# Splitting the 125-partition read-backs and the final store of a two-layer mixture-of-experts kernel into transfers of 112 and 13 partitions

## The chip, the core and the metric

The kernel runs on one core of one Trainium2 chip. The metric is device time in microseconds of that core, the median of several executions. The core has a matrix engine (PE), a vector engine (DVE), a scalar engine (ACT), GpSimd (POOL) and a sync engine (SP) that here only issues transfers; 16 DMA engines move the data, whichever engine issued the transfer.

## What is computed

Input x is 8 batches of 512 x 375 numbers. After a DCT and a projection there are 8 x 375 = 3000 tokens of 256 numbers, which go through two layers, each with an attention part and a mixture of experts. Cut to the parts that the change touches:

```python
# layer 0, experts: 16 experts, 4 chosen for each token
h1 = einsum('td,eid->tei', xf, w1);  h3 = einsum('td,eid->tei', xf, w3)
y  = einsum('tei,edi,te->td', silu(h1) * h3, w2, comb)   # comb: weights of the 4 chosen
h  = h + (y + shared_expert(xf))
# layer 1, attention: a linear scan over the 375 tokens of a batch, then a layer norm
h  = h + attn1(layernorm(h))
# layer 1, experts: 8 experts, 2 chosen for each token
out_e  = einsum('etf,efd->etd', silu(flat @ w1_e) * (flat @ w3_e), w2_e)
routed = einsum('te,etd->td', gates, out_e)              # gates: weights of the 2 chosen
h  = h + 0.5 * shared + 0.5 * routed
```

## The kernel before

A token tile is 125 tokens (`P = 125`), one token to a partition; a batch of 375 tokens is 3 tiles (`TB = 3`) and there are 24 tiles in all (`TT`). The hidden state `Hs` (tensor `hidden`) stays in on-chip memory as 125 partitions x 24 tiles x 256 floats.

The program is a sequence of phases with a barrier of all engines between them. Both expert parts work alike: GpSimd sends each token's row to a slot of its expert in DRAM, the slots are computed one after the other, and each result row is sent to DRAM (`ys0_dram`, `ys_dram`, both called `expert_results` in the profile) at the place (choice k, token). Then the rows have to come back to the tokens. These read-backs, and the store of the output, are what the change touches. All of them are issued by SP in the order of its program.

**Layer 0** (phase between barriers 5 and 6). `load_back0(b)`, lines 458 to 460, reads the results of batch b: four transfers, one for each choice k, of 125 partitions x 3 tiles x 256 floats (375 KB, 375 rows of 1 KB) into the one buffer `back0` (called `arena` in the profile). Batch 0 is issued right behind barrier 5, followed by the weights of the next attention (lines 463 to 466). Batch b, from 1 to 7, waits until GpSimd has summed batch b-1 (`summed0`), since the buffer is the same.

All engines then walk over the batches with `walk_lagged`: in step n an engine does the first stage of batch n, the second of batch n-1, and so on to the sixth of batch n-5. In a step each engine runs its stages in the fixed order of its function `attend1`:

- ACT: the decay of channel half 0 for batch b2 (lines 1013 and 1016), the copy of the transposed tile of batch b5 (line 932), then the wait for `back0_ready` and twelve scalings of batch b0 by the gate weights (line 1028), then the decay of half 1 for b2 (line 1013 again), the copy of b1, and the square roots of the layer norms.
- GpSimd: after the scalings of b0, two additions (lines 1181 and 1183) that sum the four choices; the second one raises `summed0`, on which SP's next four transfers wait.
- DVE: norms of b5 and b1, decay of b2 (lines 1553 to 1562), output of b3, decay half 1 of b2, then `combine(b0)`, which adds the sum to the hidden state (line 1531).
- PE: projections (line 803), output products (line 820) and transposes (line 535).

**Layer 1** (behind barrier 8, the end of the program). Lines 516 to 520: eight transfers of 125 partitions x 6 tiles x 256 floats (750 KB, 750 rows of 1 KB), for four quarters q and two choices k. DVE waits for both of a quarter (`back{q}`, line 1663) and adds 12 scaled tiles to `Hs` (line 1666). SP, after having issued all eight, waits quarter by quarter for `summed` and stores 750 KB of the output (lines 522 to 524), then waits for the four stores.

A completed transfer raises its semaphore by 16, so the waits count 16 for each transfer.

Of the kernel before, what the change touches and what calls it, by code (L numbers as in the profile page):

```python
# [12 lines left out]
B, L, N = 8, 512, 375  # L13
D, DK = 256, 64
P = 125
TB = N // P
TT = B * TB
LC = L // 128
# [8 lines left out]
GT = 4  # L27
GN = GT * P
NG = TT // GT
TOPK0, TOPK1 = 4, 2  # L30
# [56 lines left out]
def build(nc, x, dct, tok_w, tok_b, tok_alpha, w_in, b_in, w_out, b_out, sincos, mask, ident_in,  # L87
# [3 lines left out]
    with ctx:  # L91
        def sb(name, shape):
            return ctx.enter_context(nc.sbuf_tensor(name, shape, F32))

        def sem(name):
            return ctx.enter_context(nc.semaphore(name))
# [3 lines left out]

        scores0 = bank[0][0:P, 0:TT * E0]
        scores1 = bank[7][0:P, D:D + TT * E1]


        Hs = sb("hidden", [P, TT, D])
        XN = sb("normed", [P, TT, RW])
        XT = sb("normed_T", [128, DC, B * N])
        ident = sb("ident", [128, 128])
        stage = sb("norm_stage", [P, 2, TB, D])

        stats, mean_var, deviation, inverse = (
            [sb(f"{name}{i}", [P, TB, *dims]) for i in range(2)]
            for name, dims in (("stats", [6]), ("mean_var", [2]), ("std", []), ("inverse_std", [])))

        stats4 = sb("own_stats", [P, TB, 6])
        mean_var4 = sb("own_mean_var", [P, TB, 2])
        deviation4 = sb("own_std", [P, TB])
        inverse4 = sb("own_inverse_std", [P, TB])
# [133 lines left out]
        back0 = a.take(P, TOPK0, TB, D)  # L252
# [28 lines left out]
        back = a.take(P, TOPK1, TT, D)  # L281
# [5 lines left out]
        def s(name):  # L287
            if name not in S:
                S[name] = sem(name)
            return S[name]  # L290
# [98 lines left out]
        def _(sp):  # L389
# [66 lines left out]
            y0 = ys0_dram.rearrange("(k t p) d -> p k t d", k=TOPK0, p=P)  # L456

            def load_back0(b):
                for k in range(TOPK0):
                    sp.dma_start(back0[:, k], y0[:, k, bass.ds(b * TB, TB), :]).then_inc(s("back0_ready"), 16)  # L460

            load_back0(0)
            sp.dma_start(lraw, l1_w).then_inc(s("load_l1"), 16)
            sp.dma_start(lwo, l1_wo).then_inc(s("load_l1"), 16)
            sp.dma_start(l1w[:, :, 0, :], l1_wk).then_inc(s("load_l1"), 16)
            sp.dma_start(bbeta, l1_b_beta).then_inc(s("load_l1"), 16)
            with sp.Fori(1, B) as b:

                wait_apart(sp, s("summed0"), b, s("unused"))
                load_back0(b)  # L470
# [45 lines left out]
            yv = ys_dram.rearrange("(k t p) d -> p k t d", k=TOPK1, p=P)  # L516
            for q in range(4):
                for k in range(TOPK1):
                    sp.dma_start(back[:, k, q * 6:(q + 1) * 6, :], yv[:, k, q * 6:(q + 1) * 6, :])\  # L519
                        .then_inc(s(f"back{q}"), 16)  # L520
            ov = out.rearrange("(t p) d -> p t d", p=P)
            for q in range(4):
                sp.wait_ge(s("summed"), q + 1)
                sp.dma_start(ov[:, q * 6:(q + 1) * 6, :], Hs[:, q * 6:(q + 1) * 6, :]).then_inc(s("stored"), 16)
            sp.wait_ge(s("stored"), 64)

        @block.tensor
        def _(pe):
# [392 lines left out]
        def _(act):  # L921
            def deviations(k, b):

                act.wait_ge(*in_norm("var_ready", k, b + 1))
                act.activation(deviation[k // 3][:, :], mean_var[k // 3][:, :, 1], ACT.Sqrt, bias=eps[:, 0:1])\
                    .then_inc(norm_sem("sd_ready", k), 1)

            def copy_batch(k, b):

                act.wait_ge(*in_norm("turned", k, b + 2))  # L930
                for c in range(DC):
                    ins = act.activation(XT[:, c, bass.ds(b * N, N)], bank[4 + c][:, 0:N], ACT.Copy)  # L932
                ins.then_inc(norm_sem("xt_ready", k), 1)
# [76 lines left out]
            def decay(b, c):  # L1010
                act.wait_ge(s("l1_made1"), DC * b + c + 1)
                act.wait_ge(s("u_made"), DC * b + c + 1)
                act.activation(vsb[:, c, :], bank[1][:, 0:N], ACT.Copy).then_inc(s("vs_ready"), 1)
                act.wait_ge(s("l1_made2"), DC * b + c + 1)
                act.wait_ge(s("scanned"), DC * b + c + 1)
                act.activation(bet[:, c, :], bank[2][:, 0:N], ACT.Sigmoid, bias=bbeta[:, c:c + 1])\
                    .then_inc(s("beta_ready"), 1)

            def attend1(b0, b1, b2, b3, b4, b5):
                if b2 is not None:  # L1020
                    decay(b2, 0)
                if b5 is not None:
                    copy_batch(3, b5)
                if b0 is not None:
                    act.wait_ge(s("back0_ready"), (b0 + 1) * (16 * TOPK0))
                    for k in range(TOPK0):
                        for t in range(TB):
                            ins = act.activation(back0[:, k, t, :], back0[:, k, t, :], ACT.Copy,  # L1028
                                                 scale=gate_k0[:, k, bass.ds(b0 * TB + t, 1)])
                    ins.then_inc(s("scaled0"), 1)  # L1030
                if b2 is not None:
                    decay(b2, 1)
                if b1 is not None:
                    copy_batch(2, b1)

                if b3 is not None:
                    act.wait_ge(s("var4_ready"), b3 + 1)
                    act.activation(deviation4[:, :], mean_var4[:, :, 1], ACT.Sqrt, bias=eps[:, 0:1])\
                        .then_inc(s("sd4_ready"), 1)
                if b4 is not None:  # L1040
                    deviations(3, b4)
                if b0 is not None:
                    deviations(2, b0)

            walk_lagged(act, attend1)
            barrier(act, 6)
            act.wait_ge(s("gate1_made"), 1)
# [183 lines left out]
        def _(v):  # L1231
# [428 lines left out]
            barrier(v, 8)  # L1660

            for q in range(4):
                v.wait_ge(s(f"back{q}"), 32)
                for k in range(TOPK1):
                    for t in range(6 * q, 6 * q + 6):
                        ins = v.scalar_tensor_tensor(Hs[:, t, :], back[:, k, t, :], gate_k[:, k, t:t + 1], Hs[:, t, :],
                                                     ALU.mult, ALU.add)
                    chain(ins)
                v.sem_inc(s("summed"), 1)
# [74 lines left out]
```

## Time and profile before

| | us |
|---|---|
| median of 3 runs | 2921.36 |
| lowest, highest | 2915.18, 2921.79 |
| profiled execution, span from first to last instruction | 2925.8 |
| of it, the walk of layer 0's results and layer 1's attention (barrier 5 to barrier 6) | 284 (1639 to 1923) |
| of it, read-back, sum and store at the end | 79.8 (2846.0 to 2925.8) |

No other time is listed for the profiled execution than its span; it lies 4.4 us (0.15%) above the median.

The profile is one execution. Engine times say how long instructions ran; "SPq" is SP's queue, where an issuing instruction is held as long as it cannot hand its work on. The chain of waits is followed back from the last instruction: each piece is what the next one waited for. The DMA share of a window is the mean busy share of the 16 DMA engines.

### The profile page before, as it was taken

To read this page: it belongs to the slowest core of one execution; us is meant where nothing else is said; L and a number is where in the kernel's file an instruction comes from. 1 tells how busy PE (TensorE), PEld (TensorE's weight loads), DVE (VectorE), ACT (ScalarE), POOL (GpSimd) and SP (SyncE) were. 2 spreads that over 40 slices of the span, in tenths; PEclk is the share of its full clock that TensorE was granted. 3 is DMA by queue.
4 is the path that set the end of the run, shared out by engine and by line. 5 is a ranking of instruction groups with operands and counts; after the bars stand their busy time and mean duration, and the time that the engine had idled before them with its cause. 6 is when DMAs were issued, how large, how long until landed. Compare 5 with 4: busy or idle time off the path is not lost.

```text
span 2925.8 us, 38476 instructions
## 1 busy us (share of the span) xinstructions
PE 2214.4 (76%) x10689; PEld 1729.8 (59%) x10690; DVE 1178.0 (40%) x3544; ACT 688.3 (24%) x1707; POOL 637.5 (22%) x849
## 2 busy tenths in 40 slices
PE   7000798999999998430788256789999999999970
PEld 6000576777777776420566134546668888888860
DVE  4000575777777776710344247841111111111112
ACT  1000233334334433100233134311111212112110
POOL 0000221222222221176444234316000101010100
PEclk9555899999999999575899677889999999999995
DMA  4745551000000000042344211113014444444413
GB/s 155 73 58 59 59 60 26 1 0 0 0 0 0 0 1 11 18 151 75 109 126 120 79 57 51 63 43 88 0 54 180 170 179 168 171 173 164 172 63 118
DMA packets 112896, 226.60 MB, mean 77 GB/s; under 512 B 22133, under 2 KB 92801, under 8 KB 104371
## 3 DMA queue, kind: packets, MB, share of 16 engines
q1 hardware_dynamic: 86176, 188.60, 24.0%
q0 software_dynamic: 26640, 37.13, 4.1%
q8 instruction: 27, 0.44, 0.1%
q14 instruction: 53, 0.43, 0.0%
HBM read 185.51 MB, written 66.49 MB: 86 GB/s over the span
## 4 chain that ended last, share of the span: by engine, by line
PE 39%; POOL 5%; DMA 5%; DVE 3%; issue 3%; SPq 2%; POOLq 1%; ACT 1%; PEldq 0%; PEld 0%; DVEq 0%; ACTq 0%
PE bank L889 15%; PE bank L899 7%; PE bank L681 5%; DMA arena<-expert_results 4%; PE bank L772 4%; POOL expert_rows L1149 3%; PE bank L694 3%; PE bank L787 1%; POOLq L306 1%; SPq L519 1%; ACT arena L1028 1%; PE bank L764 1%; SPq L460 1%; POOL arena L1181 1%; PE bank L554 1%
## 5 line engine op out<-in xcount | busy, mean ns | idle before, releaser
L585 PE MATMUL bank<-arena 128*125 128x384 f32 (+1 forms) x768 | 289.6, 501 | 238.3 <-POOL arena L1110 235.1
L889 PE MATMUL bank<-arena 128*128 128x256 f32 x1984 | 435.2, 380 | 0.8 <-issue 0.8
L889 PEld LDWEIGHTS bank<-arena 128*128 128x128 f32 x1984 | 375.7, 191 | 51.3 <-issue 1.2
L1653 DVE TENSOR_TENSOR arena<-bank,arena 128x256 f32<-128x256 f32 x248 | 105.4, 425 | 550.8 <-ACT arena L1061 550.8
L585 PEld LDWEIGHTS bank<-arena 128*125 128x125 f32 x768 | 132.0, 191 | 293.6 <-issue 241.7
L959 ACT ACTIVATE arena<-bank 125x125 f32<-125x125 f32 (+2 forms) x384 | 145.4, 379 | 478.8 <-PE bank L613 478.3
L622 PEld LDWEIGHTS bank<-arena 125*125 125x125 f32 x1536 | 223.4, 189 | 51.5 <-DVE normed L1334 8.5
L604 PE MATMUL bank<-arena 128*125 128x125 f32 (+2 forms) x768 | 228.4, 379 | 2.0 <-DVE arena L1318 1.6
L1116 POOL TENSOR_TENSOR arena<-arena 125x128 f32<-125x128 f32 x192 | 89.0, 463 | 630.3 <-DVE arena L1310 630.3
L899 PE MATMUL bank<-arena 128*128 128x256 f32 x992 | 219.2, 379 | 1.0 <-issue 1.0
L622 PE MATMUL bank<-arena 125*125 125x65 f32 (+1 forms) x1536 | 212.5, 261 | 6.5 <-DVE normed L1334 6.5
L899 PEld LDWEIGHTS bank<-arena 128*128 128x128 f32 x992 | 188.4, 190 | 26.9 <-issue 1.4
L1300 DVE TENSOR_TENSOR arena<-bank,normed 125x128 f32<-125x128 f32 (+1 forms) x192 | 56.0, 292 | 365.5 <-PE bank L585 364.0
L681 PE MATMUL bank<-normed_T,arena 128*128 (+1 forms) x432 | 188.1, 597 | 19.0 <-DVEq L306 17.3
L953 ACT ACTIVATE arena<-arena 125x125 f32<-125x125 f32 (+2 forms) x384 | 190.8, 497 | 14.7 <-DVE arena L1325 13.2
L1215 POOL DMA_INDIRECT expert_results<-arena,place x62 | 60.5, 976 | 597.3 <-ACT arena L1067 587.8
L1149 POOL DMA_INDIRECT expert_rows<-normed,row_of_choice x144 | 171.5, 1191 | 54.3 <-issue 52.1
L1325 DVE CUSTOM_DVE_ANT_0 arena<-bank,arena 125x125 f32<-125x125 f32 (+2 forms) x384 | 158.4, 413 | 34.1 <-issue 29.8
L1061 ACT ACTIVATE arena<-bank 128x256 f32<-128x256 f32 x248 | 95.0, 383 | 325.6 <-PE bank L889 325.6
L764 PE MATMUL bank<-ident,arena 128*128 128x128 f32 x218 | 44.1, 285 | 149.7 <-DMA arena<-expert_rows 131.8
L613 PE MATMUL bank<-ident,arena 125*125 125x125 f32 x768 | 152.0, 279 | 6.7 <-issue 5.4
L803 PE MATMUL bank<-normed_T,arena 128*128 128x375 f32 (+1 forms) x256 | 112.1, 594 | 59.4 <-ACT normed_T L932 34.3
(156 smaller groups left out, 3173.2 us busy)
## 6 DMA issues: line engine op xcount, KB each, us to landing
arena<-ffn_w_dram SPq DMA_DIRECT2D x31, 2048.0 KB, 7.8
arena<-ffn_w_dram SPq DMA_DIRECT2D x31, 1024.0 KB, 4.9
expert_rows<-empty_row_dram SPq DMA_DIRECT2D x1, 14006.5 KB, 252.8
arena<-expert_rows SPq DMA_DIRECT2D x109, 128.5 KB, 2.1
arena<-expert_results SPq DMA_DIRECT2D x32, 375.0 KB
expert_rows<-empty_row_dram SPq DMA_DIRECT2D x1, 7967.0 KB, 386.3
arena<-expert_rows SPq DMA_DIRECT2D x31, 257.0 KB, 3.2
arena<-ffn_w_dram SPq DMA_DIRECT2D x1, 6144.0 KB, 23.5
```

The source lines that it names most:

```text
L585: m = pe.matmul(bank[(w.par + t) % 2][0:P, 0:UW], xtb[:, c, t * P:(t + 1) * P], win[:, c, bass.ds(w.hp * UW, UW)], start=(c == 0), stop=(c ...
L604: pe.matmul(bank[4 + g % 2][0:P, 0:(qt + 1) * P], qT[:, w.par, h, qt * P:(qt + 1) * P], kT[:, w.par, 0:(qt + 1) * P], start=True, stop=Tru ...
L613: m = pe.transpose(bank[6][0:P, j * P:(j + 1) * P], pr[:, w.par, h, o:o + P], ident[0:P, 0:P])
L622: m = pe.matmul(bank[7][0:P, g * (HD + 1):(g + 1) * (HD + 1)], ptT[:, g % 2, j * P:(j + 1) * P], vv[:, bass.ds(w.hp, 1), j, h, :].rearrang ...
L681: m = pe.matmul(bank[bk + r][:, 0:GN], w(i, c, f), XT[:, c, bass.ds((2 * gg + j) * GN, GN)], start=(c == 0), stop=(c == DC - 1))
L772: m = pe.matmul(bank[2 + i % 2][0:SR0, 0:2 * F0].rearrange("p (w n) -> p w n", w=2), rowsT0[:, i % 2, c, :], w0[:, bass.ds(up_expert, 1), ...
L889: m = pe.matmul(bank[f % 2][:, q * SR:(q + 1) * SR], w(i, c, f), xsT[:, i, c, :], start=(c == 0), stop=(c == DC - 1))
L899: m = pe.matmul(bank[4 + 2 * i + a_][:, 0:D], shid[:, i, f, a_ * 128:(a_ + 1) * 128], w1_2(i, f), start=(f == 0), stop=(f == FC1 - 1))
L953: act.activation(pr[:, w.par, h, o:o + wd], sm[:, g % 2, 0:wd], ACT.Exp, bias=nmax[:, g % 2:g % 2 + 1], scale=-1.0).then_inc(s("exped"), 1)
L959: act.activation(ptT[:, g % 2, 0:wd], bank[6][0:P, 0:wd], ACT.Copy).then_inc(s("ptT_ready"), 1)
L1149: pool.indirect_dma_start(out=rows_dram, out_offset=bass.IndirectOffsetOnAxis(ap=places[:, k, t:t + 1], axis=0), in_=XN[:, t, :], in_offse ...
L1325: v.tensor_tensor_reduce(sm[:, g % 2, 0:wd], bank[4 + g % 2][0:P, 0:wd], mk[:, 3 * P - wd:3 * P], -SCALE, BIG, ALU.add, ALU.min, nmax[:, g ...
```

## The change

Each of the three transfers is cut along the partitions into two, of partitions 0 to 111 and 112 to 124. The number of bytes and of rows is the same; the number of transfers doubles: 32 become 64 in layer 0, 8 become 16 in the read-back of layer 1, and 4 become 8 in the store. The waits count accordingly. Nothing is moved in the order of any engine.

```diff
+PARTS = ((0, 112), (112, P))
 def load_back0(b):
     for k in range(TOPK0):
-        sp.dma_start(back0[:, k], y0[:, k, bass.ds(b * TB, TB), :]).then_inc(s("back0_ready"), 16)
+        for lo, hi in PARTS:
+            sp.dma_start(back0[lo:hi, k], y0[lo:hi, k, bass.ds(b * TB, TB), :]).then_inc(s("back0_ready"), 16)
...
 for q in range(4):
     for k in range(TOPK1):
-        sp.dma_start(back[:, k, q * 6:(q + 1) * 6, :], yv[:, k, q * 6:(q + 1) * 6, :])\
-            .then_inc(s(f"back{q}"), 16)
+        for lo, hi in PARTS:
+            sp.dma_start(back[lo:hi, k, q * 6:(q + 1) * 6, :], yv[lo:hi, k, q * 6:(q + 1) * 6, :])\
+                .then_inc(s(f"back{q}"), 16)
...
     sp.wait_ge(s("summed"), q + 1)
-    sp.dma_start(ov[:, q * 6:(q + 1) * 6, :], Hs[:, q * 6:(q + 1) * 6, :]).then_inc(s("stored"), 16)
-sp.wait_ge(s("stored"), 64)
+    for lo, hi in PARTS:
+        sp.dma_start(ov[lo:hi, q * 6:(q + 1) * 6, :], Hs[lo:hi, q * 6:(q + 1) * 6, :]).then_inc(s("stored"), 16)
+sp.wait_ge(s("stored"), 4 * 16 * len(PARTS))
...
-act.wait_ge(s("back0_ready"), (b0 + 1) * (16 * TOPK0))
+act.wait_ge(s("back0_ready"), (b0 + 1) * (16 * TOPK0 * len(PARTS)))
...
-v.wait_ge(s(f"back{q}"), 32)
+v.wait_ge(s(f"back{q}"), 16 * TOPK1 * len(PARTS))
```

## Rows read from the trace of the kernel before

**Rows 1.** Tile expert_results, who waited for it: line, us in total, times
```profile
  ACT arena L1028: 84.5, 8
  DVE hidden L1666: 55.1, 4
```

**Rows 2.** Chain of waits, end of the program: start us, us, what
```profile
2846.00 0.33 SPq L519
...
2849.42 6.36 SPq L519
...
2881.77 18.28 DMA arena<-expert_results
```

**Rows 3.** Timelines of DVE and SP, same stretch: start, us, what, [idle before]
```profile
2861.18 4.96 DVE L1666 SCALAR_TENSOR_TENSOR hidden<-arena,gate_of_choice,hidden 125x256 f32<-125x256 f32 x12 [31.10 <-DMA arena<-expert_results]
...
2888.26 25.49 SPq L524 DMA_DIRECT2D result_dram<-hidden  x4
```

**Rows 4.** Windows: length, engines' busy times, PE clock, DMA share, GB/s
```profile
1240.00:1260.00 20.00, 19.80 (x55) 10.50 (x53) 6.73 (x14) 4.91 (x6) 15.80 (x14) 0.91 1.02 380
...
2849.00:2897.00 48.00, 0.00 (x0) 0.00 (x0) 14.78 (x36) 0.00 (x0) 0.00 (x0) 0.50 0.34 121
2899.00:2924.00 25.00, 0.00 (x0) 0.00 (x0) 4.93 (x12) 0.00 (x0) 0.00 (x0) 0.50 0.34 121
```

**Rows 5.** DMA issues of the page: transfer, count, KB each, median us to landing
```profile
arena<-expert_rows SPq DMA_DIRECT2D x109, 128.5 KB, 2.1
...
arena<-x_dram SPq DMA_DIRECT2D x8, 750.0 KB, 4.5
```

**Rows 6.** Chain of waits, one batch of layer 0's read-back: start us, us, what
```profile
1681.40 4.90 ACT arena L1028 x12
...
1690.10 1.82 POOL arena L1183
...
1692.15 0.27 SPq L460
1692.60 0.38 SPq L460
1693.16 2.35 SPq L460
1695.70 11.44 DMA arena<-expert_results
```

**Rows 7.** Timelines of SP, ACT and POOL: first batch, and the fifth (b = 4)
```profile
1639.32 6.21 SPq L460 DMA_DIRECT2D arena<-expert_results  x4
...
1655.73 4.89 ACT L1028 ACTIVATE arena<-arena,gate_of_choice 125x256 f32<-125x256 f32 x12 [30.73 <-DMA arena<-expert_results]
...
1742.04 2.22 POOL L1183 TENSOR_TENSOR arena<-arena 125x768 f32<-125x768 f32 x1 [0.18 <-POOL arena L1181]
...
1749.84 0.57 ACT L1016 ACTIVATE arena<-bank,arena 128x375 f32<-128x375 f32 x1
...
1761.00 4.89 ACT L1028 ACTIVATE arena<-arena,gate_of_choice 125x256 f32<-125x256 f32 x12 [10.59 <-DMA arena<-expert_results]
```

**Rows 8.** Timeline, ACT and PE around the scalings of batches 5 and 7
```profile
1783.54 0.86 ACT L932 ACTIVATE normed_T<-bank 128x375 f32 x2 [3.93 <-PE bank L535]
...
1784.54 5.25 PE L803 MATMUL bank<-normed_T,arena 128*128 x8 [1.15 <-DVE arena L1553]
...
1786.97 4.89 ACT L1028 ACTIVATE arena<-arena,gate_of_choice 125x256 f32<-125x256 f32 x12 [2.58 <-DMA arena<-expert_results]
...
1791.77 0.46 ACT L1013 ACTIVATE arena<-bank 128x375 f32<-128x375 f32 x1
...
1836.70 0.86 ACT L932 ACTIVATE normed_T<-bank 128x375 f32 x2 [3.45 <-PE bank L535]
...
1837.96 5.37 PE L803 MATMUL bank<-normed_T,arena 128*128 x8 [1.40 <-DVE arena L1553]
...
1848.43 0.46 ACT L1013 ACTIVATE arena<-bank 128x375 f32<-128x375 f32 x1
```

## The prediction

> **What bounds the kernel now.** Over the whole program the matrix engine and the expert weights set most of the time, and the change touches neither. What it touches lies in two stretches, so I read first who waits for the read-back rows at all, then those two stretches. ACT stood still 84.5 us in eight waits for them in layer 0, and DVE 55.1 us in four waits at the end [rows 1]. That is an upper limit for a gain on the reads; the store comes on top.
>
> The end first. From 2846.00 the chain is nothing but SP's queue at line 519, at 6.36 us a transfer, and then the DMA itself [rows 2]. DVE gets its first quarter at 2861.18, which is 15.18 = 2 x 6.36 + 2.46 us after the first issue, its last when the last read lands at 2881.77 + 18.28 = 2900.05 [rows 2], and works 4.96 us on each of the four [rows 3]; between them it waits for data. The four stores take 25.49 us of issue, again 6.37 each [rows 3]. Twelve transfers at 6.36 are 76.3 us of the 79.8 us from 2846.0 to the end of the span at 2925.8: the stretch is one unbroken row of transfers, and the remaining 3.5 us are the start of the first and the arrival of the last.
>
> Why 6.36 us for 750 KB? The DMA share there is 0.34 at 121 GB/s, in the read and in the store alike, whereas a load into 128 partitions (line 432's expert weights, with GpSimd's sends beside it) runs at share 1.02 and 380 GB/s [rows 4]. So the engines in use are about as fast in both cases (121/0.34 = 356, 380/1.02 = 373 GB/s for all sixteen), but with 125 partitions only about 5 of 16 work. With five engines each has 25 partitions x 6 rows = 150 rows, and 6.36 us / 150 = 42.4 ns a row of 1 KB.
>
> Layer 0 has the same pace. A batch goes in a ring: ACT scales (4.90 us), GpSimd adds twice and is done at 1690.10 + 1.82 = 1691.92, SP issues the next batch at 1692.15, and the DMA ends at 1695.70 + 11.44 = 1707.14 [rows 6]. Those 15.0 us are four transfers of 75 x 42.4 ns = 3.18 us, 12.7 together, and 2.3 us until the first starts and the last lands. For batches 0 to 4 this ring is the longest thing in a step.
>
> **What the change does, part by part.**
>
> *Spreading.* No row shows a transfer of 112 or of 13 partitions; the neighbours are 125 (share 0.34) and 128 (1.02) [rows 4]. An even division explains both: 125 rows go evenly to 5 engines at most, 128 to 16. By the same inference 112 = 16 x 7 goes to 16 engines and 13 to 13. The busiest engine then has 7 + 1 = 8 partitions instead of 25. The other end for the 112 is that it stays at five; for the 13, that one engine takes it all. I take 16 and 13, since 112 shares the factor with 128, and keep the other ends as rivals. [...]
>
> *Pace.* At 42.4 ns a row a pair of the end takes 8 x 6 x 42.4 = 2.04 us instead of 6.36, a pair of layer 0 8 x 3 x 42.4 = 1.02 instead of 3.18. The bound from the other side: the x loads (750 KB, 512 rows on 128 partitions) land in 4.5 us, a 128.5 KB transfer of 128 rows in 2.1 [rows 5], so 621 KB or 384 rows more cost 2.4 us. Taken by bytes that is 265 GB/s, 2.9 us a pair at the end; taken by rows it is 6.25 ns, 4.7 us a pair. I take 2.04, because share and rate of rows 4 are so near to proportional.
>
> *The end of the program.* First quarter on DVE: 2846.0 + 2 x 2.04 + 2.46 = 2852.5. A quarter of data arrives every 4.08 us, DVE needs 4.96, so **DVE becomes the bound**: 4 x 4.96 + 0.3 = 20.1, ready at 2872.6. Sixteen loads are issued by then: they need 8 x 2.04 = 16.3 us, until 2862, and stores 0 to 2 follow beside DVE's work. Left over is the last store, 2.04 us, and the 3.5 us of start and arrival: 2878.1 instead of 2925.8. Gain **47.7 us**. If stores spread worse than loads (no row has a 16-engine store of such rows) they still go at least as fast as now: 2857.5 + 4 x 6.37 + 3.5 = 2886.5, 8 us less gain.
>
> *Layer 0, batches 0 to 4.* Data: 4 x 1.02 + 2.3 = 6.4 us from first issue to landing. SP now issues eight transfers; undisturbed issues start 0.45 and 0.56 us apart [rows 6], so the eighth starts 3.5 us after the first and lands about 2.1 us later plus its own issue, near 6.0. Both are close, so I take 6.8, one issue more than 6.4, against 15.0: 8.2 us a batch. In batch 0 it is 16.4 (1655.73 - 1639.32) and the same 8.2 goes. Batch 4 takes 16.74 us from the end of line 1183 (1744.26) to the scaling at 1761.00; ACT's earlier work ends at 1750.41, 6.15 us after 1744.26 [rows 7], so the new landing at 7.0 is still the later one: 9.7. Sum 4 x 8.2 + 9.7 = **42.5 us**.
>
> *Layer 0, batches 5 to 7.* Here the walk is full and **the cover is gone sooner**. ACT must first copy the transposed tile of batch b5 (line 932, ends at 1784.40), so the scaling can begin only there instead of at 1786.97, and ends at 1789.29. The next decay (line 1013) needs PE's products, which end at 1789.79; it can start at about 1789.8 instead of 1791.77 [rows 8]. DVE, which waits for that copy, gets 2.0 us, not 8. For batch 7 the same: line 932 ends at 1837.56, plus 4.89 is 1842.45; PE ends at 1843.33, against 1848.43 [rows 8]: 5.0 us. Batch 6 has the same pattern and lies between the two; I take the mean, 3.5. Sum **10.5 us**; the further transfers land early and gain nothing.
>
> *Extra issues and waits.* 44 more transfers. In layer 0 SP has nothing else to issue in the walk but the weights behind batch 0 and batch 7, both needed much later. Counted above; nothing more.
>
> *Sum.* 47.7 + 42.5 + 10.5 = 100.7 us. Against the profiled execution: 2925.8 - 100.7 = 2825.1. That execution lies 4.4 us above the median of the runs, so the time is 2921.4 - 100.7 = **2820.7 us**. Bounds inside this case: with 6.0 in place of 6.8 in five batches and 2.1 in place of 3.5 at the last store, 5 us more gain, 2815; with the byte rate of 265 GB/s a batch needs 8.5 instead of 6.8 (8.5 us in five batches) and the end 4.9 more, 2834. Runs scatter by some 4 us to the lowest and highest shown, and batches 5 to 7 hang on how DVE and GpSimd fall beside each other: 2806 to 2838.
>
> **The rivals.**
>
> *Rows have a price of their own.* If what limits a well-spread transfer is not bytes but the making of rows, at 6.25 ns, a pair takes 4.7 us at the end and 2.35 in layer 0. The end: 8 x 4.7 + 2.46 + 4.96 + 4.7 + 3.5 = 53.2 instead of 79.8, gain 26.6. Layer 0: 9.4 + 2.3 + 0.4 = 12.1 against 15.0, 2.9 us in four batches, 4.4 in batch 4, and 10.5 less about 2 in the last three: 24.5. Together 51, time 2870. For it: the x loads. Against: their 2.4 us fits bytes as well.
>
> *The 13 partitions go to one engine.* It then has 7 + 13 partitions, 60 rows in layer 0 (2.54 us a pair) and 120 at the end (5.09). Gain 4 x 0.64 = 2.6 in each of eight batches and 12 x 1.27 at the end, 35 us in all: 2886. Against: with 125 partitions the hardware does not fall to one engine either.
>
> *Nothing changes.* The two parts share the same engines and run one behind the other, so a pair takes what one transfer took, 6.36 and 3.18: 2921. Against: share 0.34 leaves two thirds of the engines free. [...]
>
> *Slower: SP's queue is the limit.* The 6.36 us are booked on SP's queue [rows 2]. If SP itself needs them, row by row, then the pair keeps 6.36 and each further transfer adds its issue of about 0.5 us: 32 in layer 0 make 16 us, 12 at the end 5: 2942. It decides if a pair of the end takes longer than 6.36 us. Against: the first transfer of the end, with the same 750 rows, leaves SP after 0.33 us [rows 2]; only those behind it are held.
>
> **How the numbers follow.** Chances: the forecast 0.82, rows with their own price 0.08, 13 on one engine 0.04, nothing 0.03, slower 0.03. About 0.3% (9 us) is what a measurement of this kernel can tell from no change. Faster: 0.82 + 0.08 + 0.04 = 0.94; same 0.03; slower 0.03. The time is the forecast's, 2821. The range takes in the forecast's own bounds and goes part of the way to the first rival, since a price per row may be smaller than the one reckoned: 2806 to 2850.
>
> **What would show it.** In the windows of the end the DMA share should rise from 0.34 towards 1 while loads run, the pairs of SP's queue should start about 2 us apart, DVE's four blocks should follow each other without gaps and the span should end about 32 us after the first issue. In layer 0 the scalings of batches 1 to 4 should follow each other every 17.5 to 18 us instead of 25.7 (1681.40 to 1707.14 in rows 6), those of 5 to 7 every 23.5 to 24, with DVE hardly idle. A share that stays near 0.34 would refute the spreading; a share near 0.5 with pairs of 4.7 us the pace; a walk that stays at 26 us in batches 1 to 4 the ring.

## The result and the profile after

The changed kernel takes 2831.91 us (median; 2829.47 to 2834.1) against 2921.45 before: a ratio of 0.9707, 95% interval 0.9689 to 0.9725, or 89.5 us by the medians. Forecast were 2821 and a range of 2806 to 2850. The direction and the two places were right; the gain is some 11 us smaller than the 100.7 reckoned, or 13 us by the stretches below.

Profiles of this kernel differ by several microseconds before the first changed transfer (its issue comes at 1639.32 in the profile before, at 1631.47 in the one after, and at 1613 to 1625 in the later ones). So gains are taken from stretches that begin and end at the same instruction. SP's queue gives their borders (start us, us, what). First, from the kernel before, the first issue behind barrier 6:

```profile
1923.23 0.28 SPq L474 DMA_DIRECT2D arena<-earlier_dram  x1
```

and from the changed kernel:

```profile
1631.47 3.48 SPq L462 DMA_DIRECT2D arena<-expert_results  x8
...
1868.14 0.29 SPq L476 DMA_DIRECT2D arena<-earlier_dram  x1
...
2790.53 20.60 SPq L522 DMA_DIRECT2D arena<-expert_results  x16
```

Layer 0, from the first read issue to the first issue behind barrier 6: 1868.14 - 1631.47 = 236.7 us, against 1923.23 - 1639.32 = 283.9 before. The end, from the first read issue to the end of the span at 2829.7: 39.2, against 79.8. The stretch between took 922.4, before 922.8. So layer 0 gave 47.2 us (forecast 53.0) and the end 40.6 (forecast 47.7).

The waits for the read-backs, which [rows 1] had at 84.5 and 55.1 us (line, us, times):

```profile
  ACT arena L1032: 37.1, 5
  DVE hidden L1670: 30.4, 4
```

ACT now waits in five batches instead of eight: in batches 5 to 7 the data is there first. At the end DVE still waits four times. Its timeline, to be read against [rows 3]:

```profile
2799.93 4.96 DVE L1670 SCALAR_TENSOR_TENSOR hidden<-arena,gate_of_choice,hidden 125x256 f32<-125x256 f32 x12 [25.32 <-DMA arena<-expert_results]
2806.68 4.96 DVE L1670 SCALAR_TENSOR_TENSOR hidden<-arena,gate_of_choice,hidden 125x256 f32<-125x256 f32 x12 [1.78 <-DMA arena<-expert_results]
2814.21 4.96 DVE L1670 SCALAR_TENSOR_TENSOR hidden<-arena,gate_of_choice,hidden 125x256 f32<-125x256 f32 x12 [2.56 <-DMA arena<-expert_results]
2819.89 4.96 DVE L1670 SCALAR_TENSOR_TENSOR hidden<-arena,gate_of_choice,hidden 125x256 f32<-125x256 f32 x12 [0.72 <-DMA arena<-expert_results]
```

The gaps (1.78, 2.56 and 0.72 us, each ended by the DMA) say that the reads still set the pace, not DVE as forecast. The windows of the same stretch (columns as in [rows 4]: the last two are DMA share and GB/s), reads alone first, then stores alone:

```profile
2794.00:2810.00 16.00, 0.00 (x0) 0.00 (x0) 8.21 (x21) 0.00 (x0) 0.00 (x0) 0.50 1.13 227
...
2821.00:2824.00 3.00, 0.00 (x0) 0.00 (x0) 2.96 (x9) 0.00 (x0) 0.00 (x0) 0.50 0.98 345
```

The share rose from 0.34 to 1.13, as spreading would have it. The number of small packets says it more directly. This is the whole end, before (2846 to 2926) and after (2790 to 2830):

```profile
DMA packets 9061, 9.22 MB, mean 115 GB/s; under 512 B 60, under 2 KB 9060, under 8 KB 9060
...
DMA packets 9349, 9.23 MB, mean 231 GB/s; under 512 B 348, under 2 KB 9348, under 8 KB 9348
```

Both have 9000 rows. Beside them stand 60 small packets before, which is 5 for each of 12 transfers, and 348 after, which is 16 + 13 for each of 12 pairs. In layer 0 their number rises by 768, which is 32 x (29 - 5). That an engine moves one such packet for each transfer in which it takes part is inferred from these fits.

But all engines busy move 227 GB/s, not 380, so a pair of 768,000 bytes takes 3.38 us instead of the 2.04 reckoned. The stores, cut in the same way, reach 345 GB/s.

One batch of layer 0, in the chain of waits, against [rows 6] (the eight issues are 0.50 us apart):

```profile
1670.55 0.32 SPq L462
1671.05 0.32 SPq L462
...
1674.06 4.63 DMA arena<-expert_results
```

From first issue to landing it takes 1678.69 - 1670.55 = 8.1 us; it was 15.0, and 6.8 were forecast.

### The profile page after: what moved, and what is told of

The parts are those of the page before. It is cut to its first block, busy times and chain, and to the rows that moved or that the text cites. A ratio compares the mean times of both kernels' runs of the same rounds, so it can differ in the third digit from the quotient of the medians.

```text
span 2829.7 us, 38576 instructions
## 1 busy us (share of the span) xinstructions
PE 2205.4 (78%) x10689; PEld 1726.4 (61%) x10690; DVE 1171.1 (41%) x3544; ACT 688.5 (24%) x1707; POOL 637.6 (23%) x849
## 4 chain that ended last, share of the span: by engine, by line
PE 41%; DVE 5%; POOL 4%; issue 3%; DMA 2%; POOLq 1%; SPq 1%; ACT 1%; DVEq 0%; PEldq 0%; PEld 0%; ACTq 0%
PE bank L893 15%; PE bank L903 8%; PE bank L685 6%; PE bank L776 4%; POOL expert_rows L1153 3%; PE bank L698 3%; PE bank L791 2%; POOLq L307 1%; PE bank L807 1%; DMA arena<-expert_results 1%; PE bank L768 1%; DVE norm_stage L1260 1%; PE bank L558 1%; ACT arena L1032 1%; SPq L522 1%
## 5 line engine op out<-in xcount | busy, mean ns | idle before, releaser
L685 PEld LDWEIGHTS bank<-normed_T,arena 128*128 128x128 f32 x432 | 83.7, 195 | 119.4 <-issue 98.1
```

The source lines that it names most:

```text
L685: m = pe.matmul(bank[bk + r][:, 0:GN], w(i, c, f), XT[:, c, bass.ds((2 * gg + j) * GN, GN)], start=(c == 0), stop=(c == DC - 1))
```

## The experiments

The open question was why sixteen busy engines read at 227 GB/s. Three theories: the **cut** (which partitions an engine writes), the **DRAM** side (sixteen engines fetching rows of 1 KB that lie 125 KB apart), and the **small part** (the transfer of 13). All edits are against the changed kernel. In all later runs the kernel before took 2903 to 2904 us instead of 2921; each ratio is against the runs of the kernel before that were made beside it. The kernels without a ratio (near_rows, only112, only13, only120 and spread13) put other or fewer rows into the buffer, so they do not compute the result; each ran once, and only its stretches are read.

### Another cut: 120 and 5

```diff
-PARTS = ((0, 112), (112, P))
+PARTS = ((0, 120), (120, P))
```

> The changed kernel with the cut at partition 120 instead of 112: parts of 120 and 5. The changed kernel spread its reads (DMA share 1.10 at the end) but each pair took 3.36 us there ((2819.86 - 2790.53 - 2.46) / 8) instead of the 2.04 reckoned, and a batch of layer 0 took 8.1 us from first issue to landing instead of 6.4. [...] Theory DRAM: sixteen engines that fetch rows of 1 KB from addresses 125 KB apart get no more than some 230 GB/s, whatever the cut. It expects 3.3 to 3.5 us a pair and 2830 to 2836 us. Theory small part: the short transfer between the long ones is what costs; with 5 instead of 13 rows it expects a little less than 3.36, about 3.0, and 2827 us.

The store is cut at 120 too, since it uses the same `PARTS`. Measured: ratio 0.9731 (0.9715 to 0.9747); the end took 45.3 us, layer 0 240.6. Reads at the end:

```profile
2790.00:2812.00 22.00, 0.00 (x0) 0.00 (x0) 9.86 (x24) 0.00 (x0) 0.00 (x0) 0.50 1.06 198
```

198 GB/s is 3.9 us a pair, worse than 3.38. Blocks of eight partitions instead of seven did not help, and a smaller small part did not either: both the theory of the cut, in the form in which I had it (by my estimate, blocks of eight would be the faster ones), and that of the small part missed. The DRAM theory missed too, by less. That the pace moved with the cut at all speaks for the writing side.

### One transfer of 128 partitions

```diff
-back0 = a.take(P, TOPK0, TB, D)
+back0_all = a.take(128, TOPK0, TB, D);  back0 = back0_all[0:P]      # back likewise
-y0 = ys0_dram.rearrange("(k t p) d -> p k t d", k=TOPK0, p=P)
+y0 = bass.AP(ys0_dram.tensor, 0, [[D, 128], [TT * P * D, TOPK0], [P * D, TT], [1, D]])   # yv likewise
-for lo, hi in PARTS: ...
+sp.dma_start(back0_all[:, k], y0[:, k, bass.ds(b * TB, TB), :]).then_inc(s("back0_ready"), 16)
...   # waits; DRAM tensors three rows longer, filled by two small transfers at the start
```

> The changed kernel with the reads of both layers as one transfer each, of 128 partitions instead of 125: partitions 125 to 127 get the next three rows, which nobody uses, and the tensors in DRAM have three rows more, filled once at the start. The store stays cut at 112. [...] Theory DRAM: 3.4 us a transfer at the end, a little under 8 us a batch, about 2830 us. [...]

Measured: ratio 0.9677 (0.9661 to 0.9693); the end 32.3 us, layer 0 230.4. The reads, and DVE's timeline behind them:

```profile
2780.00:2793.00 13.00, 0.00 (x0) 0.00 (x0) 8.53 (x21) 0.00 (x0) 0.00 (x0) 0.50 1.10 352
```

```profile
2784.25 4.96 DVE L1672 SCALAR_TENSOR_TENSOR hidden<-arena,gate_of_choice,hidden 125x256 f32<-125x256 f32 x12 [23.07 <-DMA arena<-expert_results]
2789.36 15.18 DVE L1672 SCALAR_TENSOR_TENSOR hidden<-arena,gate_of_choice,hidden 125x256 f32<-125x256 f32 x36 [0.15 <-DVE hidden L1672]
```

The share is about the same (1.10) but 352 GB/s go through, 786,432 bytes in 2.23 us, and DVE runs its last 36 additions in one piece: here it is the bound, as the forecast had it for the changed kernel. The rows come from the same DRAM addresses plus three, so the DRAM theory is out.

### The same number of rows from nearby addresses

```diff
-yv = ys_dram.rearrange("(k t p) d -> p k t d", k=TOPK1, p=P)
+yv = ys_dram.rearrange("(k p t) d -> p k t d", k=TOPK1, p=P)
...
-yv[lo:hi, k, q * 6:(q + 1) * 6, :]
+yv[lo:hi, k, bass.DynSlice(q % 2 + 12 * (q // 2), 6, 2), :]       # back likewise
```

> The changed kernel, but the reads at the end take other rows of DRAM: each partition's rows lie 2 KB apart within its own 24 KB instead of 125 KB apart; as many rows, of 1 KB, into the same places of the on-chip memory. So the rows are not those of the tokens, and the output is not the reference's. Theory DRAM: the pace depends on where the rows lie, so a pair takes clearly less than 3.36 us, 2.0 to 2.6, and the stretch at the end 32 to 34 us instead of 39.2. Theories cut and small part: the pace is made on the writing side or by the issue, so it stays at 3.2 to 3.5 us a pair and the stretch at 39 us.

Measured: the end 37.8 us, and in the reads

```profile
2776.00:2792.00 16.00, 0.00 (x0) 0.00 (x0) 8.11 (x20) 0.00 (x0) 0.00 (x0) 0.50 1.12 240
```

which is 3.2 us a pair. The unchanged reads gave 227 GB/s in the first profile and, in a window that begins as far behind the first issue as this one, 241 in that of undo_layer0, below. Where the rows lie in DRAM makes no difference that shows, which speaks against the DRAM theory from the other side.

### The long part without the small one, and the small one without the long

only112 leaves out the transfers of 13 in the reads at the end, only13 those of 112, only120 has one transfer of 120 partitions and no second part.

```diff
 for k in range(TOPK1):
-    for lo, hi in PARTS:
-        sp.dma_start(back[lo:hi, k, q * 6:(q + 1) * 6, :], yv[lo:hi, k, q * 6:(q + 1) * 6, :])...
+    sp.dma_start(back[0:112, k, q * 6:(q + 1) * 6, :], yv[0:112, k, q * 6:(q + 1) * 6, :])...   # or 112:P, or 0:120
```

> The changed kernel without the transfers of 13 partitions in the reads at the end; those 13 partitions keep old contents there, so part of the output is wrong. Layer 0 and the store as in the changed kernel. Theory small part: eight transfers of 42 rows an engine at 42.4 ns, 1.8 to 2.0 us each; the reads are over some 17 us after the first issue instead of 29.3. Theories cut and DRAM: in proportion to the rows, 672/750 x 3.36 = 3.0 us each, and the reads over after about 26.5 us.

> The changed kernel whose reads at the end are the eight transfers of 13 partitions alone (the rest keeps old contents, so the output is wrong). It measures the small part by itself. [...] Theory small transfer: if it is a price of a transfer rather than of the place, it shows as DMA engines idle between transfers, with issues 0.35 to 0.5 us apart, and the reads over after some 6 us.

> The changed kernel whose reads at the end are of partitions 0 to 119 alone; the last five partitions keep old contents there, so part of the output is wrong. With parts of 112 alone the DMAs moved 274 to 310 GB/s (2.4 us a transfer), with transfers of 128 partitions 348 to 352 (2.25 us), with 112 and 13 about 232 (3.36 us a pair), with 120 and 5 about 201 (near 4 us a pair). [...] Theory small part alone: the long part is fast, 330 to 350 GB/s, 2.1 to 2.25 us, and the stretch 32 to 33 us, DVE being the bound.

Reads of only112, then of only13 (the middle of its short stretch), then of only120:

```profile
2781.00:2793.00 12.00, 0.00 (x0) 0.00 (x0) 6.78 (x17) 0.00 (x0) 0.00 (x0) 0.50 1.12 289
```

```profile
2777.00:2782.00 5.00, 0.00 (x0) 0.00 (x0) 3.04 (x8) 0.00 (x0) 0.00 (x0) 0.50 0.95 83
```

```profile
2781.00:2796.00 15.00, 0.00 (x0) 0.00 (x0) 6.20 (x16) 0.00 (x0) 0.00 (x0) 0.50 1.06 206
```

| transfer | bytes | GB/s | us each | if 42.4 ns a row held |
|---|---|---|---|---|
| 112 partitions | 688,128 | 289 | 2.38 | 42 rows, 1.78 |
| 13 partitions | 79,872 | 83 | 0.96 | 6 rows, 0.25 |
| sum | 768,000 | | 3.34 | 2.04 |
| pair in the changed kernel | 768,000 | 227 | 3.38 | 2.04 |
| 120 partitions | 737,280 | 206 | 3.58 | 48 rows, 2.04 |
| 128 partitions | 786,432 | 352 | 2.23 | 48 rows, 2.04 |

The two parts by themselves add up to the pair, so hardly anything is lost or won between them. Each part is slow in its own right: of the 1.3 us a pair that the forecast lacks, 0.6 are in the long part and 0.7 in the small one. only112 expected neither number well: 1.8 to 2.0 for one theory, 3.0 for the others, 2.38 measured. In only13 the engines are busy all the time (share 0.95, at 83 GB/s and 0.96 us a transfer), so the small part's price is not a pause between transfers.

only120 was to tell whether a long part of fifteen blocks of eight is fast by itself. If the small part alone cost, it should run at 330 to 350 GB/s, 2.1 to 2.25 us; measured were 206 and 3.58, and the end took 41.4 us. So this long part is slow with no small one behind it. It fits cut120 as well: 3.58 for its long part leaves 0.3 of 3.9 for the five, whose own time was not measured.

The question behind these runs and the next was whether the pace hangs on which partitions are written together. The rates differ with them: 352 GB/s for 128, 289 for 112, 206 for 120, 83 for the 13 from 112 on. The runs show the order and the rates; by what mechanism the place would set them was not shown. The time of one row goes the same way. Share times 16 engines times 1024 bytes, divided by the rate, is the mean time that one row is in transfer on its engine: 46 ns before the change (0.34 at 121 GB/s), 51 with 128 partitions, 63 with 112, 84 with 120 and 188 with 13. The last two are 1.8 and about four times 46.

### The small part to other partitions

```diff
-sp.dma_start(back[112:P, k, q * 6:(q + 1) * 6, :], yv[112:P, k, q * 6:(q + 1) * 6, :])...
+sp.dma_start(aside(2 * q + k), yv[112:P, k, q * 6:(q + 1) * 6, :])...   # unused memory, partitions 0:117:9
```

> The changed kernel, but in the reads at the end the 13 rows per tile go to partitions 0, 9, 18 to 108 of unused memory instead of 112 to 124 (those keep old contents, so part of the output is wrong). Same number of transfers, rows and engines, other places. [...] Theory small transfer: a second transfer costs the engines about 0.9 us whatever its place: 3.2 to 3.4 us a pair, 230 to 240 GB/s and a stretch of 39 us as in the changed kernel.

Measured: the end 37.4 us, and

```profile
2775.00:2790.00 15.00, 0.00 (x0) 0.00 (x0) 8.01 (x20) 0.00 (x0) 0.00 (x0) 0.50 1.12 256
```

3.0 us a pair (768,000 bytes at 256 GB/s), under the 3.2 to 3.4 of a price that does not depend on the place. The other places saved 0.2 to 0.4 us (from 3.2 us at 241 GB/s, 3.38 at 227), but of the small part's 0.96 us some 0.6 stay even where its rows lie nine partitions apart. Six rows at 42.4 ns are 0.25 of these; what the rest is, is open. That it comes from meeting the long part's writes is a guess that was not tried.

### One part undone

```diff
-for lo, hi in PARTS:
-    sp.dma_start(back0[lo:hi, k], y0[lo:hi, k, bass.ds(b * TB, TB), :]).then_inc(s("back0_ready"), 16)
+sp.dma_start(back0[:, k], y0[:, k, bass.ds(b * TB, TB), :]).then_inc(s("back0_ready"), 16)
...   # ACT's wait counts accordingly
```

> The changed kernel with layer 0's reads as before, one transfer of 125 partitions; only the reads and the store at the end are cut. If the two stretches add up independently, layer 0's stretch from the first read issue to the first issue behind barrier 6 is back at 284 us instead of 236.7, the end stays at 39.2, and the time is 47 us above the changed kernel: 40.6 us or 1.4% under the kernel before. If the cut in layer 0 also moved something in the end or the reverse, the two differ from that by more than 2 us.

Measured: ratio 0.985 (0.9832 to 0.9868), 43.1 us under the kernel before by the medians; the end 39.1 us and layer 0 281.3. The end gives what it gave in the full change (39.2), so the cut in layer 0 does not change it. Layer 0 is back within 2.6 us of 283.9, a little more than the 2 us that had been allowed; the 2.6 us are spread over the batches, and their cause is open.

### The changed kernel and read128 on one chip

> The changed kernel once more, on the same chip as the next run, since the first comparison of the changed kernel and that of read128 ran on different chips (the kernel before took 2921 and 2904 us there). Expected: the same ratio to the kernel before, 0.969 to 0.973, and the stretch from the first read issue at the end to the end of the span 39 us, that of layer 0 about 237 us.

> The kernel read128 again (reads of 128 partitions in one transfer, the store cut at 112), beside the changed kernel. By the profiles it saves 39.2 - 32.3 = 6.9 us at the end and 236.7 - 230.4 = 6.3 us in layer 0 against the changed kernel and pays for two small transfers at the start, up to 3 us: expected 10 to 13 us, 0.35 to 0.45%, under the changed kernel. If the gain at the end is given back elsewhere, the two are within 0.2% of each other.

Measured: the changed kernel 2813.19 us, ratio 0.9689 (0.9671 to 0.9706); read128 2807.24 us, ratio 0.9668 (0.965 to 0.9686). By stretches read128 is 38.4 - 32.3 = 6.1 us shorter at the end and 236.9 - 231.5 = 5.4 in layer 0, a little less than the 6.9 and 6.3 expected. By whole runs it is 6.0 us (0.2%) lower in the median, not the 10 to 13 us expected. The intervals of the two ratios overlap, but all five of its runs (at most 2811.48) lie below all five of the changed kernel (at least 2811.94). So read128 is the better one, in both stretches and in whole time, by less than the stretches promise. Where the other 5.5 us go is open: the runs of one kernel differ by up to 10 us, and what read128 pays for its two transfers at the start does not show as a price of its own.

## Why the prediction was right, and where it was off

- **What bounds the kernel** held: five busy engines of sixteen. The share went from 0.34 to 1.13 when the rows were cut evenly, and the small packets count five engines a transfer before and 16 and 13 after. The counts of other cuts follow the same rule: in cut120 there are 240, which is 15 + 5 for each of 12 pairs, and in the reads of only13 there are 104, which is 8 x 13.
- **Spreading** to 16 engines held, and with it the direction (0.9707). The even division that the prediction inferred from the shares of 125 and 128 partitions agrees with those counts: 5 engines for 125 partitions, 16 for 112, 15 for 120, 13 for 13 and 5 for 5. In one thing the rival of no change is borne out: the two parts take as long together as one behind the other, 2.38 + 0.96 for 3.38.
- **Pace** is the step that failed. The prediction took 42.4 ns a row as a property of the engine, and believed in it because five engines with 1 KB rows into 125 partitions and sixteen with 3 KB rows into 128 had nearly the same rate for their share (121 GB/s at 0.34, 380 at 1.02). With parts of 112 and 13 it is 2.38 us for 42 rows and 0.96 us for 6. The bound that it gave by bytes, 2.9 us, was too low; the one by rows, 4.7, was not reached, and rows are not what costs, since 768 rows took 2.23 us in read128. That the time came out between the forecast and the 2834 of the byte rate is in part luck: the pace at the end was worse than that rate, a batch of layer 0 (8.1 us) better than its 8.5.
- **The end**: the first quarter came after 9.4 us instead of 6.5, DVE did not become the bound, and the end took 39.2 us instead of 32.1. In read128, where the pace is nearly as reckoned (2.23 us instead of 2.04), it is 32.3 and DVE is the bound. So the rest of that reckoning held in sum. In part two small errors cancel: in read128 the first quarter comes after 7.2 us (6.5 reckoned), and 4.9 us follow DVE's last addition (5.5 reckoned, in which the start of the first transfer was counted a second time).
- **Layer 0, batches 0 to 4**: scalings begin every 18.9 to 19.7 us (1659.78, 1678.71, 1698.38, 1718.08) instead of the 17.5 to 18 forecast; 35.1 us of gain instead of 42.5, for the same reason: 8.1 us from first issue to landing instead of 6.8. In read128 the whole stretch took 230.4 and 231.5 us, a gain of 52.4 to 53.5 by the profile before; 53.0 had been reckoned.
- **Layer 0, batches 5 to 7**: the cover is gone sooner, as forecast. The scalings of batches 5 and 6 (ACT's timeline):

```profile
1741.01 0.86 ACT L936 ACTIVATE normed_T<-bank 128x375 f32 x2 [4.32 <-PE bank L539]
1741.75 4.89 ACT L1032 ACTIVATE arena<-arena,gate_of_choice 125x256 f32<-125x256 f32 x12
1747.03 0.48 ACT L1017 ACTIVATE arena<-bank 128x375 f32<-128x375 f32 x1 [0.39 <-PE bank L807]
...
1765.44 4.89 ACT L1032 ACTIVATE arena<-arena,gate_of_choice 125x256 f32<-125x256 f32 x12
```

  The scaling follows line 936 at once, with no wait for a DMA, and line 1017 waits 0.39 us for PE; batches come 23.7 us apart (23.5 to 24 forecast). Gain of the three 11.6 us (2.3, 3.75 and 5.5) instead of 10.5. One sign did not show: DVE was to be hardly idle, but it works 40.54 of the 49 us from 1741 to 1790 (83%), beside 45.83 of 56 (82%) before (1787 to 1843).
- **Rivals.** None of them took the forecast's place. The 13 partitions go to 13 engines by the count of small packets, the share did not stay at 0.34, and a pair takes 3.38 us and not the 6.36 or more of the last two. The measured pace lies between the forecast and the rival of a price per row; neither reckoned with the place that is written.

## What to carry to other kernels

A transfer of 125 partitions uses five of sixteen DMA engines here (60 small packets for 12 transfers), and a DMA share near a third (0.34) in a stretch that waits for transfers is how it shows; cutting it evenly brought 2.9 to 3.1% of the whole. If memory allows, read 128 partitions and ignore the surplus: one transfer, 352 GB/s, where 112 and 13 make 227 to 241. When a reckoning takes a rate from one shape to another, take it from a transfer that writes the same partitions in the same blocks, and see which engine becomes the next bound: in batches 5 to 7 of layer 0 the faster reads of read128 bring nothing more, 23.7 us a batch in both kernels.

## What the hardware showed that was not expected

The DMA share went with the number of engines that take part (by the small packets 0.34 with 5, 0.95 with 13, 1.06 with 15, 1.10 to 1.13 with 16), not with how much they move: at a share of 0.95 to 1.13 the same 1 KB rows went at 83, 206, 227, 289 and 352 GB/s, depending on which partitions a transfer has. An even cut with larger blocks (120 = 15 x 8) was slower (206 GB/s) than 112 = 16 x 7 (289), though only one engine fewer takes part. And the stores with the cut that slows the reads ran at 345 GB/s at share 0.98, 47 ns a row by the same reckoning, where the reads took 82 ns (227 at 1.13). The profile of near_rows has the same for its stores (334 GB/s at 0.95 from 2803 to 2806). This suggests that it is writing into the on-chip memory that pays, not reading from it; both windows are three microseconds long, and it was not tried by itself.
